# Decay attention heads: the diagonal block transposed in two 64-row tiles

**Profiler page.** One profiled execution on the slowest core, in us unless ns is written; L12 is line 12 of the kernel. 1 busy time (PEld: TensorE's weight loads), 2 busy tenths in 40 slices (PEclk: granted clock), 3 DMA queues, 4 the chain that ended last, 5 costly groups with the idle time before them and its releaser, 6 DMA issues. The chain is left out here.

```text
span 3188.0 us, 47974 instructions
## 1 busy us (share of the span) xinstructions
PE 2812.0 (88%) x15761; PEld 1701.5 (53%) x15761; DVE 1916.2 (60%) x4248; ACT 1544.5 (48%) x2936; POOL 975.0 (31%) x1386
## 2 busy tenths in 40 slices
PE   8999999999998189999697189999669999997889
PEld 3444444444445079989354079998334554544543
DVE  7558878888745844443455844443776664526852
ACT  4237777777771045454211044453345555255644
POOL 4312222222211035453111034543355443120111
PEclk9869999999998689999898599999888999998989
DMA  8712222222213234443101234443444442300001
GB/s 291 231 36 68 68 79 64 74 73 64 80 29 95 99 90 90 93 86 60 47 0 41 92 93 92 90 84 60 113 127 117 108 106 62 79 1 0 0 7 47
DMA packets 185015, 249.79 MB, mean 78 GB/s; under 512 B 40905, under 2 KB 129737, under 8 KB 184801
## 3 DMA queue, kind: packets, MB, share of 16 engines
q1 hardware_dynamic: 153024, 212.12, 22.6%
q0 software_dynamic: 30720, 33.98, 6.7%
q10 hardware_dynamic: 1056, 1.02, 0.1%
HBM read 154.49 MB, written 90.92 MB: 77 GB/s over the span
## 5 line engine op out<-in xcount | busy, mean ns | idle before, releaser
L2058 DVE CUSTOM_DVE_ANT_0 s0Ah_SD<-s0Ah_ps_s,s0Ah_table 128x1024 f32<-128x1024 f32 x512 | 608.2, 1223 | 181.0 <-PE s0Ah_ps_s L2116 181.0
L2082 ACT ACTIVATE s0Ah_PM<-s0Ah_ps_x 128x512 f32<-128x512 f32 x1024 | 530.4, 601 | 201.0 <-PE s0Ah_ps_x L2150 99.4
L2116 PE MATMUL s0Ah_ps_s<-s0Ah_plus_k,s0Ah_plus_q 48*128 48x512 f32 x1024 | 424.7, 476 | 0.9 <-DMA s0Ah_plus_k<-s0A_parts 0.9
L2038 POOL TENSOR_TENSOR s0Ah_DG<-s0Ah_SD,s0Ah_mx 128x128 f32<-128x128 f32 x512 | 205.5, 401 | 579.5 <-DVE s0Ah_mx L2058 579.5
L2116 PEld LDWEIGHTS s0Ah_ps_s<-s0Ah_plus_k,s0Ah_plus_q 48*128 48x128 f32 x1024 | 167.7, 193 | 249.6 <-DVE s0Ah_mx L2058 156.2
L2161 PE MATMUL s0Ah_ps_v<-s0Ah_PM,s0A_V 128*17 128x512 f32 x2048 | 272.8, 605 | 0.0
L2141 PE MATMUL s0Ah_ps_x<-s0Ah_plus_q,s0Ah_plus_k 50*128 50x512 f32 (+3 forms) x640 | 238.2, 389 | 0.0
L2141 PE MATMUL s0Ah_ps_x<-s0Ah_minus_q,s0Ah_minus_k 50*128 50x512 f32 (+3 forms) x640 | 219.4, 391 | 0.0
L2339 DVE CUSTOM_DVE_ANT_0 s4Ch_SD<-s4Ch_ps_s,s4Ch_table 128x264 f32<-128x264 f32 x448 | 168.4, 429 | 83.3 <-PE s4Ch_ps_s L2420 80.7
L2368 ACT ACTIVATE s4Ch_PM<-s4Ch_ps_x 128x512 f32<-128x512 f32 (+1 forms) x256 | 131.2, 564 | 114.4 <-PE s4Ch_ps_x L2447 114.3
L2150 PE MATMUL s0Ah_ps_x<-top_ident,s0Ah_DG 128*128 128x128 f32 x512 | 169.3, 331 | 0.0
(11 more groups left out here) (461 smaller groups left out, 6676.8 us busy)
## 6 DMA issues: line engine op xcount, KB each, us to landing
s1W_raw_w<-in_L_ffn_w SPq DMA_DIRECT2D x16, 1024.0 KB
s3W_raw_w<-in_L_ffn_w SPq DMA_DIRECT2D x16, 1024.0 KB
s0A_parts<-s0Ap_sp_top SPq DMA_DIRECT2D x24, 512.0 KB
s0A_parts<-s0Ap_sp_rest SPq DMA_DIRECT2D x24, 512.0 KB
s0Ah_plus_q<-s0A_parts SPq DMA_DIRECT2D x64, 128.0 KB, 2.7
s0Ah_plus_k<-s0A_parts SPq DMA_DIRECT2D x64, 128.0 KB, 3.1
s0Ah_minus_q<-s0A_parts SPq DMA_DIRECT2D x64, 112.0 KB, 2.6
s0Ah_minus_k<-s0A_parts SPq DMA_DIRECT2D x64, 112.0 KB, 2.8
```

The lines of the kernel that those rows point to most:

```text
L2038: nc.gpsimd.tensor_tensor(DG[p % 3][:, r * TB + t, :], SD[i % NSD][:, t * P:(t + 1) * P], mx[p % 3][:, r * TB + t:r * TB + t + 1].to_broad ...
L2058: nc.vector.tensor_tensor_reduce(SD[i % NSD][:, :], ps_s[i % 2][:, :, :].rearrange("p a n -> p (a n)"), table[:, (TB - 1 - t) * P:(TB - 1 ...
L2082: nc.scalar.activation(PM[n % NPB][:, :], ps_x[u % NX][:, :], ACT.Exp).then_inc(e_ok, 1)
L2116: x = nc.tensor.matmul(ps_s[i % 2][:, half, :], q[at(r), t * P:(t + 1) * P], k[at(r), half * GT:(half + 1) * GT], start=True, stop=True)
```

**Timings so far.**

| what | value |
|---|---|
| time, median of three | 3158.37 us |
| profiled execution, its time | 3189.82 us |
| profiled execution, span | 3188.0 us |
| TensorE busy, of the span | 2812.0 us (88%) |
| VectorE busy | 1916.2 us (60%) |
| ScalarE busy | 1544.5 us (48%) |
| mean granted TensorE clock, whole span | 0.924 |
| units of the decay heads, first to last Exp | 199.5 to 960.8 us |
| from 300 to 800 us: TensorE busy, granted clock | 500 us, 1.00 |

**Reference program.**

```python
scores = jnp.einsum('bhqd,bhkd->bhqk', qh, k_rec) / math.sqrt(d)
t = jnp.arange(s, dtype=jnp.float32)
decay = jnp.exp(-LAMBDA_DECAY * jnp.abs(t[:, None] - t[None, :]))
scores = scores * decay[None, None, :, :]
attn = jax.nn.softmax(scores, axis=-1)
out = jnp.einsum('bhqk,bhkd->bhqd', attn, v_rec)
```

**Patch.** The diagonal block of a unit is transposed in two tiles of 64 rows. Each tile takes 64 rows of `DG` and fills 64 of the 128 columns. The tile on the row half of `shifted` (`near`) comes after the first shifted half, the one on the row half of `score` (`far`) at the end, behind a wait for the first tile. The half of the queries that holds the diagonal goes first, so halves (`half`) and their order (`turn`) are now two things, linked by `turn_of`. `x_mm` is counted for both banks only at the end of a unit (by the second shifted half and by `far`), and `exps` waits once, for both. The values find their banks by turn.

```diff
+    def turn_of(t, half):
+        return half ^ (t // G)
...
             def exps(i):
-                for half in range(2):
-                    u, n = use_of(i, half), 2 * i + half
-                    act.wait_ge(x_mm, START + u + 1)
+                act.wait_ge(x_mm, START + use_of(i, 1) + 1)
+                for turn in range(2):
+                    u, n = use_of(i, turn), 2 * i + turn
                     if n >= NPB:
                         act.wait_ge(pv_mm, START + (n - NPB) // 4 + 1)
                     nc.scalar.activation(PM[n % NPB][:, :], ps_x[u % NX][:, :], ACT.Exp).then_inc(e_ok, 1)
...
-            def shifted(i, half):
+            def shifted(i, turn):
                 p, t, r = i // U, i % U // 2, i % 2
-                u = use_of(i, half)
-                if half == 0 and i % U == 0:
+                u, half = use_of(i, turn), turn_of(t, turn)
+                if turn == 0 and i % U == 0:
...
-                if cut == after:
+                if turn == 1:
                     x.then_inc(x_mm, 1)
...
-            def diagonal(i):
+            def diagonal(i, z):
+
                 p, t, r = i // U, i % U // 2, i % 2
-                u = use_of(i, t // G)
+                u = use_of(i, 0)
+                at_z = slice(z, z + P // 2)
+                lo = t % G * P + z
                 pe.wait_ge(dg_ok, START + p * U + 2 * t + 2 - r)
-                nc.tensor.transpose(ps_x[u % NX][:, t % G * P:(t % G + 1) * P], DG[p % 3][:, r * TB + t, :],
-                                    ident[:, :]).then_inc(x_mm, 1)
+                return nc.tensor.transpose(ps_x[u % NX][:, lo:lo + P // 2], DG[p % 3][at_z, r * TB + t, :],
+                                           ident[at_z, at_z])
...
-                diag = i % U // 2 // G
-                for half in range(2):
-                    if ahead < N:
-                        score(ahead, half)
-                    shifted(i, half)
-                    if half == diag and diag == 0:
-                        diagonal(i)
-                if diag == 1:
-                    diagonal(i)
+                near, far = i % 2 * 64, (1 - i % 2) * 64
+                if ahead < N:
+                    score(ahead, 0)
+                shifted(i, 0)
+                diagonal(i, near).then_inc(near_mm, 1)
+                if ahead < N:
+                    score(ahead, 1)
+                shifted(i, 1)
+                pe.wait_ge(near_mm, START + i + 1)
+                diagonal(i, far).then_inc(x_mm, 1)
```

More of the change, by code:

```diff
@@ L1954, in heads_decay @@
     x_mm, e_ok, pv_mm, ov_ok = ph.sem("x_mm"), ph.sem("e_ok"), ph.sem("pv_mm"), ph.sem("ov_ok")
-    nr_ok, table_ok = ph.sem("nr_ok"), ph.sem("table_ok")
+    nr_ok, table_ok, near_mm = ph.sem("nr_ok"), ph.sem("table_ok"), ph.sem("near_mm")
     N = NP * U
@@ L1959, in heads_decay, with use_of @@
     with_m = lambda r: slice(r * 64, r * 64 + MROW)
-    def use_of(i, half):
+    def use_of(i, turn):
         turns = min((i + TURN) // U + 1, NP)
-        return 2 * i + half + turns
+        return 2 * i + turn + turns
+    def turn_of(t, half):
+        return half ^ (t // G)
     def turn_use(p):
@@ L2156, in values @@
                     for half in range(2):
-                        j, w = 2 * r + half, 4 * (p * TB + t) + 2 * r + half
-                        pe.wait_ge(e_ok, START + use_of(2 * (p * TB + t) + r, half) + 1)
+                        j, turn = 2 * r + half, turn_of(t, half)
+                        w = 4 * (p * TB + t) + 2 * r + turn
+                        pe.wait_ge(e_ok, START + use_of(2 * (p * TB + t) + r, turn) + 1)
                         if t == 0:
```

**Forecast.** TensorE was taken to set the pace in the decay heads. The 67 us saved there would turn into a wait for ScalarE, a pair taking 2.91 instead of 2.86 us, 12 us more over 256 pairs: 3170 us, range 3118 to 3205.

**After the run.** Slower: a run takes 0.61% more time than it did.

The changed kernel takes 3177.39 us (median of 42 runs, 3163.11 to 3217.42), the kernel before 3158.75 us beside it: ratio 1.0061, 95% interval 1.0047 to 1.0075. It is slower by about 19 us, as forecast (3170 us, 3118 to 3205). The ratio leaves out the longest run, 3217.42 us, which lies over 1.5% above the fastest.

The account below looks back on a forecast made before the run.

Parts of the forecast that it names:

- The main cause: Decay heads: saved TensorE time turns into a wait for ScalarE; a small loss likeliest, slower by over 0.2% at 0.54.
- What bounds the decay heads before the change: Decay heads: TensorE sets the pace; VectorE idles 97.9 of 500 us waiting for scores, and ScalarE's Exp waits too.
- The time the tiles hide: Diagonal transpose of each unit: 0.13 of its 0.27 us hidden beside the shifted products, an estimate.
- 67 us less TensorE work: Decay heads: the hidden 0.13 us a unit, taken over 512 units.
- The wait, step by step: Pair's second unit: its second product waits for the first unit's Exp until about 1.65 us; pair 2.9 to 3.0 us.
- the 2.91, called a middle value: Pair of units in the decay heads: 2.91 us instead of 2.86, 12 us more over 256 pairs.
- The strongest way to be faster: Decay heads: tiles overlap wholly, banks free in time; pair 2.66 us, kernel about 3107 us; faster by over 0.2% 0.33.

**Why the prediction was right.**

**The main cause.** It was predicted that the tiles free TensorE time and that the wait which comes with them gives it back, with a little more. That is what happened. In the changed kernel both Exps of a unit wait for the far tile, the unit's last work; with three result banks the second shifted product of the next unit needs the first of these Exps done. Putting only this joint wait into the kernel before took it from about 3159 to 3263.2 us, +104 us; the changed kernel, with the tiles and the new order of halves as well, is at 3177.4 us, 86 us below that. What is left is the measured loss of about 19 us. The proof that the Exp stands in the way: with the first Exp cut to a quarter of its columns and nothing changed on TensorE, the changed kernel took 3082.53 us (2.67 us a pair of units instead of 2.99), while the same cut in the kernel before moved it only from about 3160 to 3153.16 us, and the interval of that ratio takes in 1.

**What bounds the decay heads before the change.** It was predicted that TensorE sets the pace there and that ScalarE and VectorE only wait. For ScalarE a run shows it: a shorter Exp gave the kernel before nothing clear of noise (ratio 0.9975, 0.9947 to 1.0003). For VectorE only the trace speaks: it idles 97.9 of 500 us for scores while TensorE is busy all 500.

**The time the tiles hide.** The prediction took 0.13 us of the diagonal's 0.27 us a unit as hidden. This term was mis-sized: a unit that doesn't wait takes 0.62 us in the trace after, 0.92 us before, so 0.30 us is won. The sum of 67 us less TensorE work still came out too high, not too low: from 300 to 800 us TensorE's busy time fell from 1.47 to 1.38 us a unit, 47 us over 512 units, because the pair's second unit waits and the rest of its products then run alone. The Trainium skill, page "TensorEngine Tiling (Array Packing)", section "Key Properties", says that a change of tiling mode drains TensorE, and that different tiles run in parallel. The trace is in line with both: the unit became shorter by 0.30 us, at least the whole 0.27 us that the diagonal took alone. No run separates the drain from the overlap.

**The wait, step by step.** Predicted from the unit's first product: Exp at 0.94 to 1.04 us, second product of the next unit at about 1.65, values 0.25 to 0.34 later, pair about 2.91. Measured: Exp at 0.88 us (602.36 - 601.48), second product at 1.52, values 0.43 later, pair 2.93. The Exp came earlier because the tiles hide more: the unit's second product started at 0.31 us, not at 0.40 to 0.48. The values came later; the far tile stands between them and that product, and why it takes 0.43 us wasn't tested. The two misses nearly cancel, and that is luck. Luck, too, is the 2.91, called a middle value: the prediction's own terms make 2.89 to 2.98 us, and the middle of these, 2.935, would have given 19 us more instead of 12. As predicted, products wait once a pair (167 times in 334 units), and none after the values. A mean pair, 2.99 against 2.95 us from 300 to 800 us, costs 500 x (1/334 - 1/339) = 0.022 us a unit, over the 482 units with scores about 11 us. The prediction had 12 us for the whole kernel.

**What was not foreseen.** The rest of the 19 us is, as far as the traces show, in the last 30 units, where no scores are left. From VectorE's last pass to the last Exp they took 42.2 us in the kernel before and 45.5 us in a trace of the changed kernel at full clock. In another trace of the changed kernel the granted clock fell there to 0.50, that is 1.2 GHz, its pairs took 4.6 us, and the stretch took 62.4 us, 17 us more. In this stretch TensorE had no score products left to fill a part of the wait for the Exp: from 930 to 940 us it was busy 8.88 us in the trace at full clock, where the kernel before was busy all 10.00 us. Score products with old operands, kept going in these units, brought the ratio from 1.0061 to 1.0028, took away the long executions (none of 10 above 3176.54 us, against 21 of 42) and left the tail of their one trace at full clock. The page "TensorE: Matmul & The Clock Gate" of the Trainium skill, section "What's actually happening", says that the clock is gated by how busy the array has recently been and that activity releases it. The traces agree only in part: from 900 to 908 us, ahead of the fall, TensorE was busy 7.05 us in the trace whose clock fell and 6.87 us in the one whose clock didn't, and in the trace with the far tile behind the values the clock fell right after TensorE had been busy all of 880 to 896 us. Why it falls in one execution and not in another stays open. How often it falls in the changed kernel wasn't counted; a mean loss of 5 us (19 less 11 and 3) to 10 us (the gain of the added products) from a drop of 17 us would mean a third to three fifths of the executions, which is an estimate.

**The other side.** The strongest way to be faster was put at 3107 us, with 2.66 us a pair, if the tiles overlapped wholly and the wait cost almost nothing. The tiles did overlap, and the wait cost about 104 us by itself, so this condition failed. The sum behind it isn't confirmed by the 2.67 us a pair of the shortened Exp: there products still waited for the Exp once a pair (46.7 of 500 us), and 2.86 us less twice the diagonal's 0.27 would be 2.32, not 2.66. That the two numbers meet is chance. Undoing the joint wait by another order (half without the diagonal first, far tile later) took 3189.06 us, since the far tile then stood behind the values, ScalarE idled 136.5 of 500 us for it, and products waited for ScalarE again. That an order exists which keeps both gains was not shown.

**What to carry to other kernels.**

When an edit saves work on the engine that sets the pace, follow what it does to the moment at which each buffer is handed over: a consumer that starts later returns its buffer later, and with few buffers the saving turns into a wait between two engines that take turns. To price such a wait, put it alone into the old kernel, and shorten the suspected consumer in both kernels; here only the kernel that waited for it got faster clear of noise. Compare single traces stage by stage, as their spans can order two kernels the wrong way round.

**What the runs showed of the hardware.**

- Two 64-row transposes beside products on the other row half cost far less than one 128-row transpose between them: 0.62 us for a unit that doesn't wait instead of 0.92, though each tile is recorded at 0.24 us and the full one at 0.33.
- The same program ran its last 30 units at a granted clock of 0.50 in one execution and 1.00 in another: 62.4 against 45.5 us. Products that feed nothing, put into that stretch, were free in time (892.9 to 938.4 us, again 45.5) and went with a lower total, a ratio of 1.0028 instead of 1.0061.
